# LayerNorm, gates and decays batch by batch, key norms from transposed keys, and scaling from one side in a gated delta rule kernel

## The chip, the cores and the metric

The kernel runs on one core of one Trainium2 chip. Its time is the device time of one execution in microseconds (us). Inputs and output are float32. TensorE is called PE below, VectorE DVE, ScalarE ACT, GpSimd POOL and SyncE SP (SP issues most DMAs, ACT some).

## The reference

A layer of gated delta rule attention, times a gate from a small ternary feed-forward network, with a residual. Four batches of 512 rows of 256 channels, 16 heads in 4 groups with one key and value head for each group, 128 channels for each head.

```
xn    = layernorm(x)                                   # 4 x 512 x 256
qkv   = silu(causal_conv4(xn @ qkv_w.T))               # 24 tiles of 128 channels
q, k  = l2norm(q) / sqrt(128), l2norm(k)
alpha = exp(log_sigmoid(xn @ gk_w.T) / 16);  beta = sigmoid(xn @ b_w.T)      # one for each row and head
for t:  S = S * alpha_t
        S = S + outer(k_t, (v_t - k_t @ S) * beta_t)
        o_t = q_t @ S
s = (rmsnorm(o) * out_norm_w * silu(xn @ g_w.T)) @ o_w.T
f = ternary(w3) @ (sigmoid(ternary(w1) @ xn) * (ternary(w2) @ xn))
out = x + s * silu(f)
```

## The kernel before, in words

**Tasks.** A task n (NI = 16 of them) is one batch (n // 4) and one group of four heads (n % 4). The 512 rows of a batch are four chunks (c = 0 to 3) of 128 rows. Inside a chunk the recurrence becomes matrix products with the inverse of a triangular matrix; between chunks a state S (128 x 512, four heads) is carried.

**Front stages of a task** (they run one pass ahead): P0 to P5 project key, value and four query tiles, four matmuls each; ACT copies the tile twice (`conv_start`), DVE adds three taps (Ca, Cb, Cc) and, after a tanh on ACT, makes the SiLU (H0 gives the transposed keys KT, H1 the transposed values VT, H2 to H5 the queries). G0 to G3 project the output gate. TK and TV transpose keys and values on PE. SK: ACT squares KT, four matmuls against a column of ones sum the squares (`stats_k` on PE), DVE adds the epsilon and POOL raises to -0.5 (`norm_k`, result rk). GR is the Gram matrix of the keys, one 128 x 128 block for each chunk; ACT scales its rows by rk (`gram_scaled`, stage GS), PE transposes it (`gram_t`, GT), and DVE scales the other side and masks it (`gram_cols`). E0 to E3 make decays between rows (PE, then exp on ACT). BB0 to BB3 (`build_b`, DVE, two instructions each) multiply the two into the triangular matrices BP. SQ sums the query squares, QK and QR weigh queries.

**The inverse.** SP writes the 32 x 32 diagonal blocks of BP to DRAM and reads them back in another layout (`blocks_out`), POOL inverts them in 62 small multiplications and subtractions (IV0 to IV2, lines 1050 and 1053), SP writes and reads the result back (`store_inverses`, `place_inverses`) into U. In the next pass Lt (DVE, four 32 x 32 transposes) and Lc, Ld, Le, Lf (PE, then ACT or DVE) widen the inverse from 32 to 128 rows. Ra, Rb, Rc, Rd are the recurrence of a chunk; the last chunk's three (Ra3, Rb3, Rc3) run another pass later, with the output stages FN, FS, OT, OUT.

**Passes.** `bodies` runs 18 passes k = -1 to 16. Each engine has a written order of stages (`ORDER`, lines 76 to 90), and executes them strictly in that order. In pass k, front stages are of task k+1, the L and R stages of task k. `before=` names functions that run once, in pass -1, in front of a stage. PE's results of the front stages go through a ring of three PSUM banks (`ring`, `wait_bank`): a use waits until the use three places earlier was read (`FREED`).

**Ahead of the passes** stands a first block: load all of x, bn_stats of 16 tiles, one Newton square root for all of them (`rsqrt_steps`), scale 16 tiles, transpose them on PE and copy them to xnT. Only at its end do the passes begin: `scalars` projects both gates of all 16 tiles, `log_sigmoids`, `cumsums`, `decays`, `transpose_rows` and `row_splits` make the decays of all four batches, in front of P0, P2, SK (PE), P0, H0 (ACT) and Ca0, Cc0, Ca1 (DVE). SP stores the split rows with four DMAs and reads back those of the first task (`row_parts`), which E0 needs. POOL clears T32, X32, X64, HX, GX, acc, T64 and U in the first block.

Of the kernel before, what the change touches and what calls it, by code (L numbers as in the profile page):

```python
# [147 lines left out]

RSQRT_STEPS = 3 + 3 * NEWTON


def rsqrt_steps(dve, sem, done, x, h, y, t):


    dve.wait_ge(sem, done)
# [1126 lines left out]
```

## Time and profile before

| | us |
|---|---|
| median of 3 runs (1236.5 to 1238.34) | 1236.89 |
| the profiled execution | 1229.84 |
| its span, first to last instruction | 1228.0 |
| PE busy in the span | 1153.3 |
| DVE, POOL, ACT busy | 804.8, 642.9, 610.5 |

The profile is of one execution, and its own time stands beside its span. A busy PE is read together with its idle time: matmuls are pipelined, so the cost of a group of matmuls is the distance from its start to the start of the next group, not its own length. Columns of the rows further down are explained where they first appear.

### The profile page before, as it was taken

The page shows a single profiled execution, that of the slowest core. Times are in us where ns is not written, and L with a number is a line of the kernel's source. Part 1 is how long each engine was busy: PE and PEld are TensorE (multiplying, and loading weights), DVE is VectorE, ACT ScalarE, POOL GpSimd, SP SyncE. Part 2 cuts the span into 40 slices and gives each one's busy share as a digit, 9 for nine tenths or more (in the row PEclk, how much of TensorE's full clock was granted, in tenths as well). Part 3 has the DMA queues.
Part 4 walks back from the last instruction along what each step waited for, and adds up shares of the span by engine and source line. Part 5 has one row for each costly group of instructions (what it writes and reads, how often), then busy time and mean ns, then how long its engine had stood idle before and what let it go on. Part 6 is the DMA issues. An engine that isn't in the chain of part 4 may idle for free. (4 is left out here: it accounts for less than half of the span.)

```text
span 1228.0 us, 21471 instructions
## 1 busy us (share of the span) xinstructions
PE 1153.3 (94%) x7202; PEld 839.4 (68%) x7202; DVE 804.8 (66%) x1622; ACT 610.5 (50%) x1269; POOL 642.9 (52%) x1231
## 2 busy tenths in 40 slices
PE   3776999999999999999999999999999999788998
PEld 2543667676768686777777777767777767675665
DVE  6453758686858585858585858686867676464433
ACT  1342546464647473737374747464646565322111
POOL 5035465656564747383838383747474756551400
PEclk9677989999999999999999999999999999999999
DMA  3111111212121211212121211222111211300111
GB/s 105 55 52 44 53 45 53 62 53 63 53 62 53 59 56 52 64 48 67 46 52 53 62 53 45 70 46 69 45 53 48 56 48 52 106 18 5 39 47 47
DMA packets 99096, 66.26 MB, mean 54 GB/s; under 512 B 76528, under 2 KB 84016, under 8 KB 98992
## 3 DMA queue, kind: packets, MB, share of 16 engines
q1 hardware_dynamic: 87643, 44.01, 13.2%
q10 hardware_dynamic: 11349, 20.93, 5.6%
q8 instruction: 57, 0.93, 0.3%
q14 instruction: 47, 0.39, 0.1%
HBM read 54.03 MB, written 10.88 MB: 53 GB/s over the span
## 5 line engine op out<-in xcount | busy, mean ns | idle before, releaser
L441 PE MATMUL bank<-xnT,wt 128*128 128x512 f32 x640 | 310.5, 614 | 18.7 <-ACT gr L706 10.3
L1050 POOL TENSOR_TENSOR blkt<-blkU,blkB 128x126 f32<-128x126 f32 (+22 forms) x496 | 195.3, 394 | 95.8 <-DMA blkB<-diag 58.2
L798 DVE SCALAR_TENSOR_TENSOR taps<-taps,cwt 128x511 f32<-128x511 f32 (+2 forms) x288 | 217.9, 761 | 21.7 <-ACT taps L652 17.1
L1053 POOL TENSOR_TENSOR blkU<-blkU,blkt 128x126 f32<-128x126 f32 (+22 forms) x496 | 209.8, 423 | 38.9
L441 PEld LDWEIGHTS bank<-xnT,wt 128*128 128x128 f32 x640 | 116.2, 196 | 119.9 <-issue 97.0
L519 PE MATMUL bank<-wot,OT 128*128 128x256 f32 x512 | 128.0, 395 | 0.0
L674 ACT ACTIVATE th<-bank 128x512 f32<-128x512 f32 x64 | 38.2, 597 | 145.5 <-PE bank L441 145.5
L519 PEld LDWEIGHTS bank<-wot,OT 128*128 128x128 f32 x512 | 96.3, 198 | 12.1 <-issue 0.5
L1059 POOL TENSOR_TENSOR rk<-kx,nhalf 128x4 f32<-128x4 f32 x16 | 16.3, 1018 | 166.7 <-DVE kx L826 166.7
L846 DVE SCALAR_TENSOR_TENSOR PT<-bank,rk,PT 128x512 f32<-128x512 f32 x64 | 48.0, 750 | 77.5 <-PE bank L503 77.5
L1079 POOL TENSOR_TENSOR Kh<-Kn,wk 128x512 f32<-128x512 f32 x48 | 50.2, 1048 | 92.0 <-PE bank L604 86.3
L594 PE MATMUL bank<-RY,PT 128*128 128x128 f32 x512 | 93.6, 280 | 0.0
L1072 POOL TENSOR_TENSOR fo<-fx,nhalf 128x16 f32<-128x16 f32 x16 | 53.1, 3318 | 60.5 <-DVE fx L920 60.5
L757 ACT ACTIVATE OB<-OB,fo 128x128 f32<-128x128 f32 x256 | 81.2, 390 | 1.1 <-POOL fo L1072 0.3
L592 PE MATMUL bank<-S,QT 128*128 128x128 f32 x384 | 76.8, 282 | 2.0 <-ACT RY L728 2.0
L664 ACT ACTIVATE th<-taps 128x512 f32<-128x512 f32 x96 | 60.4, 630 | 35.3 <-DVE taps L798 35.1
L483 PEld LDWEIGHTS bank<-cs,sqr 128*128 128x128 f32 x512 | 66.1, 196 | 15.9 <-issue 14.8
L594 PEld LDWEIGHTS bank<-RY,PT 128*128 128x128 f32 x512 | 74.5, 193 | 1.1
L1036 POOL TENSOR_TENSOR QT<-QT,gr 128x512 f32<-128x512 f32 x48 | 60.9, 1270 | 27.3 <-ACT gr L706 27.3
L651 ACT COPY taps<-bank 128x512 f32<-128x512 f32 x96 | 55.6, 579 | 37.5 <-PE bank L441 22.0
L592 PEld LDWEIGHTS bank<-S,QT 128*128 128x128 f32 x384 | 61.1, 193 | 17.6 <-issue 13.9
L912 DVE TENSOR_REDUCE so<-o 128x4 f32<-128x512 f32 x64 | 43.4, 679 | 42.2 <-ACT o L751 42.1
(186 smaller groups left out, 2270.7 us busy)
## 6 DMA issues: line engine op xcount, KB each, us to landing
wt<-in_wa ACTq DMA_DIRECT2D x31, 512.0 KB, 3.5
wot<-in_wo SPq DMA_DIRECT2D x16, 512.0 KB, 3.5
blkB<-diag SPq DMA_DIRECT2D x16, 512.0 KB, 3.9
diag<-BP SPq DMA_DIRECT2D x64, 64.0 KB, 2.0
blkU<-in_cst SPq DMA_DIRECT2D x16, 256.0 KB, 2.7
tri_d<-blkU SPq DMA_DIRECT2D x16, 256.0 KB, 2.0
U<-tri_d SPq DMA_DIRECT2D x128, 32.0 KB, 2.1
wt<-in_wa ACTq DMA_DIRECT2D x15, 256.0 KB, 2.9
```

What stands on the lines that cost most here:

```text
L441: mm = pe.matmul(bank(name)[:, :], wt[:, t if t < 6 else t - 4, kk, :], xnT[:, kk, bass.ds((n // NG) * SEQ, SEQ)], start=(kk == 0), stop=( ...
L483: mm = pe.matmul(bank("SQ0")[:, 4 * c + h:4 * c + h + 1], sqr[c % 2][:, h * P:(h + 1) * P], cs[:, C_ONES:C_ONES + 1], start=True, stop=True)
L519: mm = pe.matmul(bank(f"OUT{c}")[:, 0:D], OT[c % 2][:, h * P:(h + 1) * P], wot[:, h, :], start=(h == 0), stop=(h == HG - 1))
L592: pe.matmul(bO[:, h * P:(h + 1) * P], heads(QT[p], c)[:, h, :], S[:, h * P:(h + 1) * P], start=True, stop=False)
L594: mm = pe.matmul(bO[:, h * P:(h + 1) * P], heads(PT[p], c)[:, h, :], RY[:, h * P:(h + 1) * P], start=(c == 0), stop=True)
L651: act.copy(xr[t % 2][:, :], bank(f"P{t}")[:, :])
L664: act.activation(th[t % 2][:, :], cacc[t % 2][:, :], ACT.Tanh, scale=0.5).then_inc(C["th"].sem, 1)
L757: last = act.activation(o, o, ACT.Identity, scale=fo[:, 4 * c + h:4 * c + h + 1])
L798: dve.scalar_tensor_tensor(a[:, d:SEQ], b[:, 0:SEQ - d], cwt[:, t, 3 - d:4 - d], a[:, d:SEQ], ALU.mult, ALU.add).then_inc(C["conv"].sem, 1)
L1036: pool.tensor_tensor(q, q, gr[:, :], ALU.mult).then_inc(C["qt"].sem, 1)
L1050: pool.tensor_tensor(t, col, row, ALU.mult).then_inc(sub.sem, 1)
L1053: pool.tensor_tensor(u, u, t, ALU.subtract).then_inc(sub.sem, 1)
```

## The change

**LayerNorm and decays in two sets.** Set 0 is batch 0, set 1 is batches 1 to 3. The first block loads x of batch 0 first, makes its statistics (`center`), its inverse deviation in one pow on POOL (`deviations`), scales and transposes it, and then makes the statistics of the other 12 tiles. Loads of the first weights and taps move into it, some of them to ACT's queue. The scaling, transposes and copies of batches 1, 2, 3 (`scale_rows`, `x_transposes`, `x_copies`) and the gates and decays of set 1 are put between stages of pass -1. The clearing of U, T64 and acc moves to POOL's first SK. SP stores one block of rows ahead of `row_parts`, and the other three after `blocks_out(0)`, ahead of `store_inverses(0)`.

**Key norms.** The key square now comes from the bank that TK filled (rows of chunk c in the partitions), so a DVE `tensor_reduce` sums it; the four matmuls of SK are gone. POOL adds the epsilon, takes the pow, and makes rk squared (rk2) and an inverse norm times one half (ik).

**One-sided scaling.** `gram_cols` reads the unscaled Gram bank and scales only by rk2; `gram_scaled` (ACT) and `gram_t` (PE) are gone. In exchange the values are divided by the norm (`v_rows`: four activations with ik, in place of one mul), the evicted solution is scaled back by rk (`rb`: activation with a scale, in place of a copy), and `ra` scales by eG itself (sR is gone).

**Orders.** All four orders are new; POOL runs SK and FN ahead of Rk0. The ring has 33 places in place of 36.

```
 ORDER = dict(
     pe="""
-        P0 Ra3 P1 Rb3 P2 Rc3 SK Lc0 TK E0 Ld0 E1 E2 GR Le0 TV P3 GT Lf0 Lc1 E3 P4 Rb0 OT0 P5 Rd0 Ld1
-        Rc0 OT1 OUT0 Le1 Ra1 OT2 OUT1 Rb1 QR1 Lf1 Rc1 OT3 G0 Rd1 OUT2 G1 G2 SQ0 Ra2 SQ1 SQ2 OUT3 SQ3
-        G3 Rb2 QK0 QK1 Rc2 QK2 QR2 QK3 QR3 Rd2""".split(),
+        Ra3 P0 P1 Rb3 P2 Rc3 TK E0 E1 Lc0 P3 Ld0 E2 GR Le0 TV E3 Lf0 Lc1 Rb0 P4 Ld1 Rd0 OT0 P5 Rc0
+        OT1 OUT0 Ra1 OT2 OUT1 Le1 OT3 Rb1 G0 Lf1 G1 Rc1 SQ0 Rd1 SQ1 OUT2 Ra2 SQ2 SQ3 QK0 QK1 QR1
+        OUT3 Rb2 QK2 QK3 Rd2 QR2 Rc2 G2 G3 QR3""".split(),
     act="""
-        P0 P1 Rb3 H0 SK P2 Rc3 Lc0 TK E0 H1 Ro3 E1 E2 GS Le0 P3 TV Lf0 E3 FS0 Rb0 H2 Lc1 FS1 P4 H3
-        FS2 Rc0 P5 Le1 FS3 Rb1 H4 QR1 H5 G0 SQ0 SQ1 Rc1 G1 G2 Lf1 SQ2 Ro0 SQ3 Ro1 G3 Rb2 Rc2 Ro2 QR2
-        QR3""".split(),
+        P0 P1 Rb3 H0 P2 TK Rc3 Lc0 Ro3 H1 E0 E1 E2 P3 Le0 E3 H2 Lf0 TV Lc1 Rb0 FS0 P4 FS1 H3 FS2 Rc0
+        P5 FS3 Le1 Rb1 H4 Ro0 H5 SQ0 SQ1 G0 Rc1 G1 SQ2 Lf1 SQ3 Ro1 QR1 Rb2 Rc2 Ro2 QR2 G2 G3 QR3""".split(),
     dve="""
-        Ra3 Ca0 Cb0 Cc0 Ca1 H0 Lt Cb1 Cc1 SK Ld0 H1 Rs3 Ca2 Cb2 FN Cc2 GT BB0 BB1 BB2 BB3 Ca3 OT0 H2
+        Ra3 Ca0 Cb0 Cc0 Ca1 H0 Cb1 Lt Cc1 SK Ca2 H1 Ld0 Rs3 Cb2 FN Cc2 GT BB0 BB1 BB2 BB3 H2 Ca3 Cb3
...
     pool="""
-        Rk0 SK Rk1 FN Rk2 IV0 IV1 IV2 QR1 QR2 QR3""".split())
+        SK FN Rk0 Rk1 Rk2 IV0 IV1 IV2 QR1 QR2 QR3""".split())
...
+        SETS = ((0, 1), (1, 3))
+        def center(dve, j):
...
+        def deviations(pool, j):
+            b0, nb = SETS[j]
+            pool.wait_ge(s_ln, LN[j] + 8 * nb + 1)
+            ts = slice(4 * b0, 4 * (b0 + nb))
+            pool.tensor_tensor(ry[:, ts], vx[:, ts], nhalf[:, 0:4 * nb], ALU.pow).then_inc(s_pow, 1)
+        def scale_rows(dve, b):
+            dve.wait_ge(s_pow, 1 + (b > 0))
+            for t in range(4 * b, 4 * b + 4):
+                dve.tensor_scalar(X[t], X[t], mv[:, 2 * t:2 * t + 1], ry[:, t:t + 1], ALU.subtract, ALU.mult).then_inc(s_ln, 1)
+        def x_transposes(pe, b, to):
+            pe.wait_ge(s_ln, rows_scaled(b))
+            if b > 1:
+                pe.wait_ge(s_xte, 2 * b)
+            for kk in range(KD):
+                for j in range(4):
+                    mm = pe.transpose(to[kk][:, j * P:(j + 1) * P], X[4 * b + j][:, kk * P:(kk + 1) * P], ident)
+                mm.then_inc(s_xt, 1)
...
-                def gram_t(n, p, _):
-                def stats_k(n, p, _):
...
-                       before=dict(P0=scalars, P2=cumsums, SK=transpose_rows),
+                       before=dict(P0=lambda: scalars(0), P2=lambda: cumsums(0), TK=lambda: transpose_rows(0),
+                                   G0=lambda: x_transposes(pe, 1, (bX, bZ)), G1=lambda: x_transposes(pe, 2, (bX, bZ)),
+                                   SQ0=lambda: x_transposes(pe, 3, (bX, bZ)), SQ1=lambda: scalars(1), QK2=lambda: cumsums(1),
+                                   G2=lambda: transpose_rows(1)),
...
-                def gram_scaled(n, p, _):
...
                 def k_rows(n, p, _):
                     wait(act, C["tkp"], n, 1)
+                    wait(act, C["sqp"], n - 1, 4)
+                    act.activation(sqr[1][:, :], bank("TK0")[:, :], ACT.Square).then_inc(C["sk"].sem, 1)
...
-                    act.mul(Vn[p][:, :], bank("TV0")[:, :], 0.5).then_inc(C["vn"].sem, 1)
+                    for c in range(NC):
+                        last = act.activation(Vn[p][:, c * P:(c + 1) * P], bank("TV0")[:, c * P:(c + 1) * P], ACT.Identity,
+                                              scale=ik[p][:, c:c + 1])
...
-                    act.copy(RY[:, :], bY[:, :]).then_inc(C["ye"].sem, 1)
+                    act.activation(RY[:, :], bY[:, :], ACT.Identity, scale=rk[p][:, c:c + 1]).then_inc(C["ye"].sem, 1)
...
-                       before=dict(P0=softplus, H0=decays),
+                       before=dict(P0=lambda: softplus(0), H0=lambda: decays(0), SQ0=lambda: x_copies(act, 1, (bX, bZ)),
+                                   SQ1=lambda: x_copies(act, 2, (bX, bZ)), G1=lambda: x_copies(act, 3, (bX, bZ)),
+                                   SQ3=lambda: softplus(1), QR2=lambda: decays(1)),
...
-                    dve.tensor_scalar(kx[:, :], bank("SK0")[:, 0:NC], 4e-6, None, ALU.add).then_inc(C["nk"].sem, 1)
+                    dve.tensor_reduce(kx[:, :], heads(sqr[1]), AX.X, ALU.add).then_inc(C["nk"].sem, 1)
...
-                        last = dve.scalar_tensor_tensor(gr[:, c * P:(c + 1) * P], bank("GT0")[:, c * P:(c + 1) * P],
-                                                        rk[p][:, c:c + 1], cs[:, C_STR:C_STR + P], ALU.mult, ALU.mult)
+                        last = dve.scalar_tensor_tensor(gr[:, c * P:(c + 1) * P], bank("GR0")[:, c * P:(c + 1) * P],
+                                                        rk2[p][:, c:c + 1], cs[:, C_STR:C_STR + P], ALU.mult, ALU.mult)
...
-                       before=dict(Ca0=log_sigmoids, Cc0=decays, Ca1=row_splits), after=ffn,
+                       before=dict(Ca0=sigmoids, Cc0=lambda: decays(0), Ca1=lambda: row_splits(0), Cc2=lambda: scale_rows(dve, 1),
+                                   Ca3=lambda: scale_rows(dve, 2), Cb3=lambda: scale_rows(dve, 3), SQ3=lambda: log_sigmoids(1),
+                                   QK2=lambda: log_gates(1), QK3=lambda: decays(1), G2=lambda: row_splits(1)), after=ffn,
...
-                    pool.tensor_tensor(rk[p][:, :], kx[:, :], nhalf[:, 0:NC], ALU.pow).then_inc(C["kn_"].sem, 1)
+                    pool.tensor_scalar(ku[:, :], kx[:, :], 4e-6, None, ALU.add).then_inc(C["ku"].sem, 1)
+                    wait(pool, C["ku"], n, 1)
+                    pool.tensor_tensor(rk[p][:, :], ku[:, :], nhalf[:, 0:NC], ALU.pow).then_inc(C["kn_"].sem, 1)
...
+                    pool.tensor_tensor(rk2[p][:, :], rk[p][:, :], rk[p][:, :], ALU.mult).then_inc(C["kn_"].sem, 1)
+                    pool.tensor_scalar(kq[:, :], kx[:, :], 4e-6, 0.5, ALU.add, ALU.mult).then_inc(C["ku"].sem, 1)
+                    wait(pool, C["ku"], n, 2)
+                    pool.tensor_tensor(ik[p][:, :], kq[:, :], rk[p][:, :], ALU.mult).then_inc(C["kn_"].sem, 1)
                     pool.tensor_tensor(by(wk[p][:, :]), by(wK[:, g]), r, ALU.mult).then_inc(C["ks_"].sem, 1)
-                    pool.tensor_tensor(by(sR[p][:, :]), by(eG[:, g]), r, ALU.mult).then_inc(C["ks_"].sem, 1)
...
                 for n in range(NI):
                     blocks_out(n, n % 2)
+                    if n == 0:
+                        sp.wait_ge(s_split[1], 5)
+                        for b in range(1, 4):
+                            sp.dma_start(rows[b * P:(b + 1) * P], rowp[1][:, b - 1]).then_inc(s_rows, 16)
+                        sp.wait_ge(s_late, 4)
                     if n >= 2:
                         out_weights(n - 1)
                     store_inverses(n)
```

## Rows read from the trace of the kernel before

**Rows 1.** Stretches: length, busy of PE, PEld, DVE, ACT, POOL; granted clock, DMA share, GB/s.
```profile
100.00:120.00 20.00, 10.41 (x35) 5.34 (x35) 6.54 (x10) 5.75 (x10) 9.99 (x21) 0.72 0.17 42
...
180.00:1000.00 820.00, 817.66 (x5382) 606.55 (x5380) 590.55 (x1173) 472.51 (x992) 483.99 (x949) 0.99 0.20 56
```

**Rows 2.** Waits of PE, 180 to 1000 us: waiter, releaser, total, times, longest.
```profile
PE bank L466 <- DVE VT L816: 0.8, 2, 0.4
```

**Rows 3.** Timeline, PE, one steady pass: start, length, instruction, shapes, count.
```profile
305.66 0.95 PE L474 MATMUL bank<-cs,sqr 128*128 128x1 f32 x8
306.54 1.15 PE L533 MATMUL bank<-T,BP 128*64 128x64 f32 x16
...
314.45 0.60 PE L457 MATMUL bank<-cs,VT 128*128 128x128 f32 x4
314.98 1.15 PE L555 MATMUL bank<-U,X 128*64 128x64 f32 x16
```

**Rows 4.** Timeline, LayerNorm up to the first projection.
```profile
4.99 5.92 DVE L290 BATCH_NORM_STATS2 SG<-QT 128x6 f32<-128x256 f32 x16 [4.99 <-DMA QT<-in_x]
...
12.01 1.11 DVE L297 TENSOR_SCALAR sqr<-SG 128x16 f32<-128x16 f32 x1
...
17.47 5.26 DVE L302 TENSOR_SCALAR QT<-QT,SG,sqr 128x256 f32<-128x256 f32 x16
...
27.18 0.69 DVE L307 COPY xnT<-bank 128x512 f32<-128x512 f32 x1 [0.85 <-PE bank L322]
...
28.49 12.23 PE L612 MATMUL bank<-BP,xnT 128*128 128x32 f32 x64 [1.35 <-PEq L248]
...
40.54 5.35 PE L441 MATMUL bank<-xnT,wt 128*128 128x512 f32 x8
```

**Rows 5.** Timeline, gates and decays of pass -1.
```profile
43.32 1.28 ACT L765 ACT_TABLE_LOAD   x1
44.62 0.63 ACT L765 ACTIVATE SG<-SG 128x512 f32<-128x512 f32 x1
...
54.86 0.68 DVE L816 SCALAR_TENSOR_TENSOR KT<-th,taps 128x512 f32<-128x512 f32 x1
```

**Rows 6.** Timeline, first triangular matrices and their inverse, next pass's Lt and matrices.
```profile
69.97 0.42 DVE L858 TENSOR_TENSOR BP<-PT,gr 128x256 f32<-128x256 f32 x1
...
78.13 0.74 POOL L1050 TENSOR_TENSOR blkt<-blkU,blkB 128x31 f32<-128x31 f32 x1 [18.10 <-DMA blkB<-diag]
...
106.35 0.23 POOL L1053 TENSOR_TENSOR blkU<-blkU,blkt 128x16 f32<-128x16 f32 x1
...
116.90 0.69 DVE L865 STREAM_TRANSPOSE T<-U 32x512 f32<-32x512 f32 x1
...
132.12 0.42 DVE L858 TENSOR_TENSOR BP<-PT,gr 128x256 f32<-128x256 f32 x1
```

**Rows 7.** Timeline, DVE, steady passes: Lt and the last half of BB3.
```profile
242.13 0.69 DVE L865 STREAM_TRANSPOSE T<-U 32x512 f32<-32x512 f32 x1
304.41 0.69 DVE L865 STREAM_TRANSPOSE T<-U 32x512 f32<-32x512 f32 x1
318.66 0.42 DVE L858 TENSOR_TENSOR BP<-PT,gr 128x256 f32<-128x256 f32 x1
635.50 0.42 DVE L858 TENSOR_TENSOR BP<-PT,gr 128x256 f32<-128x256 f32 x1
684.89 0.70 DVE L865 STREAM_TRANSPOSE T<-U 32x512 f32<-32x512 f32 x1 [0.50 <-DMA U<-tri_d]
```

**Rows 8.** Groups of instructions: busy us, mean ns, idle before and releaser.
```profile
L912 DVE TENSOR_REDUCE so<-o 128x4 f32<-128x512 f32 x64 | 43.4, 679 | 42.2 <-ACT o L751 42.1
L798 DVE SCALAR_TENSOR_TENSOR taps<-taps,cwt 128x511 f32<-128x511 f32 (+2 forms) x288 | 217.9, 761 | 21.7 <-ACT taps L652 17.1
L1059 POOL TENSOR_TENSOR rk<-kx,nhalf 128x4 f32<-128x4 f32 x16 | 16.3, 1018 | 166.7 <-DVE kx L826 166.7
```

**Rows 9.** Weight DMAs of line 375, from issue to landing.
```profile
DMA to landing us min/median/max: 2.6/3.4/4.6
```

More of the change, by code:

```diff
@@ new lines, in attention_kernel, with scratch @@
+        SETS = ((0, 1), (1, 3))
+        bst, mv, vx, ry = (KT[1][:, lo:hi] for lo, hi in ((0, 96), (96, 128), (128, 144), (144, 160)))
+        c0, bgs = SG[1][:, 0:C_END - C_ALL], SG[1][:, C_END - C_ALL:C_END - C_ALL + 64].rearrange("p (k o) -> p k o", k=KD)
+        def scratch(t, at, *widths):
+            views = []
+            for w in widths:
+                views.append(t[:, at:at + w])
+                at += w
+            return views
+        sig = [scratch(QT[1], 1536, *(4 * [128])), scratch(QT[1], 0, *(4 * [384]))]
@@ new lines, in rows_scaled, with x_copies @@
+        def rows_scaled(b):
+            return 13 if b == 0 else 13 + 25 + 4 * b
+        def x_transposes(pe, b, to):
[6 more added lines that the diff above has]
+                mm.then_inc(s_xt, 1)
+        def x_copies(act, b, to):
+            for kk in range(KD):
+                act.wait_ge(s_xt, 2 * b + kk + 1)
+                act.copy(xnT[:, kk, b * SEQ:(b + 1) * SEQ], to[kk][:, :]).then_inc(s_xte, 1)
@@ L255, in _ @@
+        C["outp"].start = 1
+        for name, per in dict(wkv=1, wq=1, wg=1, cl=1, wol=1, rowl=3, dgw=4, dgr=1, eye=1, tuw=1, ur=8).items():
+            C[name] = Count(sem(name + "_dma"), per, 16)
+        with nc.Block() as block:
             @block.sync
@@ L451, in gram @@
                     mm.then_inc(C["grp"].sem, 1)
-                def gram_t(n, p, _):
-                    wait(pe, C["gh"], n, 1)
-                    wait_bank(pe, "GT0", n)
-                    for c in range(NC):
-                        mm = pe.transpose(bank("GT0")[:, c * P:(c + 1) * P], gsb[:, c * P:(c + 1) * P], ident)
-                    mm.then_inc(C["gtp"].sem, 1)
                 def rows_of(src, ready, k, name, done):
@@ L468, in rows_of @@
                     return go
-                def stats_k(n, p, _):
-                    wait(pe, C["sq"], n, 1)
-                    wait_bank(pe, "SK0", n)
-                    for c in range(NC):
-                        mm = pe.matmul(bank("SK0")[:, c:c + 1], sqr[1][:, c * P:(c + 1) * P], cs[:, C_ONES:C_ONES + 1],
-                                       start=True, stop=True)
-                    mm.then_inc(C["stat"].sem, 1)
                 def stats_q(n, p, c):
-                    wait(pe, C["sq"], n, 2 + c)
+                    wait(pe, C["sq"], n, 1 + c)
                     if c == 0:
@@ L676, in gate_tanh @@
                         weights(act, n + 1, "wq", 2, 6)
-                def gram_scaled(n, p, _):
-                    wait(act, C["kn_"], n, 1)
-                    wait(act, C["grp"], n, 1)
-                    wait(act, C["tvp"], n, 1)
-                    for c in range(NC):
-                        last = act.activation(gsb[:, c * P:(c + 1) * P], bank("GR0")[:, c * P:(c + 1) * P], ACT.Identity,
-                                              scale=rk[p][:, c:c + 1])
-                    last.then_inc(C["gh"].sem, 1)
                 def k_rows(n, p, _):
                     wait(act, C["tkp"], n, 1)
+                    wait(act, C["sqp"], n - 1, 4)
+                    act.activation(sqr[1][:, :], bank("TK0")[:, :], ACT.Square).then_inc(C["sk"].sem, 1)
                     wait(act, C["kh"], n - 2, 3)
@@ new lines, in log_gates @@
+                def log_gates(j):
+                    nb = SETS[j][1]
+                    zs, na, ez, spl = sig[j]
+                    dve.wait_ge(s_log[j], 1)
+                    dve.scalar_tensor_tensor(spl, zs, 0.0, ez, ALU.min, ALU.subtract).then_inc(s_zc[j], 1)
+                    dve.wait_ge(s_zc[j], 3)
+                    sv = spl.rearrange("p (b c o) -> p b c o", b=nb, c=NC)
+                    for b in range(nb):
+                        for dst, o, f in ((gates[j][0], 0, 1.0 / 16.0), (gates[j][1], 16, 1.0)):
@@ L1116, in place_inverses @@
                             sp.dma_start(dst, src).then_inc(C["ur"].sem, 16)
[L1118 to L1125 removed]
+                sp.wait_ge(s_split[0], 5)
+                sp.dma_start(rows[0:P], rowp[0][:, 0]).then_inc(s_rows, 16)
+                sp.wait_ge(s_rows, 16)
                 row_parts(sp, 0)
```

359 lines of the change are left out of this document (182 added, 177 removed).

## The prediction

> **What bounds the kernel now.** I read the stretches first, to see where PE is full and where it isn't. From 180 to 1000 us PE is busy 817.66 of 820 us; in 100 to 120 us it is busy 10.41 of 20 [rows 1]. Then the list of waits says whether that full stretch hides stalls: PE waited 0.8 us in it [rows 2]. So in the passes PE's own instruction stream is the bound, and a matmul group taken from it shortens a pass, as long as nothing else comes late. Third, the timeline of the start: PE's first projection begins at 40.54 us [rows 4], BB3 of task 0 ends at 70.39, the inverse runs on POOL from 78.13 to 106.58, and Lt of task 0 starts at 116.90 [rows 6]. There a chain through DVE, SP and POOL is the bound, not PE.
>
> A second loop stands close to PE's. In a steady pass Lt starts at 304.41 and BB3 ends at 319.08, 14.7 us later [rows 7]. From BB3's end through the DMAs, the inverse and its placement to the next Lt it took 48.97 us where Lt did wait for it (635.92 to 684.89, wait 0.50) [rows 7]. Together 63.6 us.
>
> I cut the kernel at the end of BB3: task 0 (70.39), task 1 (132.54) [rows 6], then 14 passes to task 15, then a tail in which nothing changes but scalings.
>
> **The start, up to BB3 of task 0.** Before, bn_stats took 5.92/16 = 0.37 us a tile from 4.99 [rows 4]. Now 4 tiles: 1.5, aggregates and the epsilon 0.6 to 1.5 (line 297 alone took 1.11), the pow 1.02 [rows 8], scaling 4 x 5.26/16 = 1.3; that is 9.6 to 10.5. PE and ACT transpose and copy batch 0 while DVE does 12 more tiles (4.4) with their aggregates (about 1) and epsilon: block end at 15.2 to 17.0, plus 0.6 as between DVE's last copy (27.87) and line 612 (28.49) [rows 4]. I take PE at 16.5. `scalars(0)` is 16 of 64 matmul records, 12.23/4 = 3.1 us, so P0 starts at 19.6 in place of 40.54: **20.9 us earlier**. POOL's clears (8 us) move behind this and lie beside DVE and PE.
>
> From P0 to KT (H0) it was 15.0 us (40.54 to 55.54) [rows 4, 5]. Eight matmuls of P0 and P1 took 5.35; at half clock they take about 6.9, since `cumsums` now stands behind matmuls that follow more idle time. Gates, decays and splits are a quarter as wide, which saves about 2.5 on DVE and ACT. One microsecond is left: KT at 33.6.
>
> From KT to the end of BB3 it was 14.85 us. Gone: three of four row stores (about 1.3), scaled Gram and PE transposes (about 1.7). New: a reduce (0.68 [rows 8]) and `scale_rows(1)` (1.3) in DVE's line ahead of GT; these lie beside PE, which has E0, E1, P3, E2, GR to do. PE's GR is last there, 9.3 us after KT at half clock; GT and BB follow. That gives BB3's end at 46.7 us, **23.7 us earlier** than 70.39.
>
> **From there to BB3 of task 1: something is given back.** The inverse chain itself would end at 46.7 + 7.74 + 28.45 = 82.9 [rows 6]. But pass -1 now also holds 24 of 32 x transposes, 48 of 64 records of `scalars` and all decays of set 1, in PE's, DVE's and ACT's lines, and they are a serial chain: P5, its ACT copies (54.7), the gate weights (about 4 us [rows 9]), G0, transposes of batch 2 after H5 and copies of batch 1 (62), batch 3 (67), `scalars(1)` at 68: 48 records are 9.2 us at the rate of rows 4 and half that at full clock, so 73 to 77; DVE 1.5, ACT two activations and a table load 2.4 (the load is 1.28 of it [rows 5]), SQ3 to QK1 and `log_gates` 5, `cumsums`, another table load, `decays` 4, `row_splits` five instructions 2.8: 90 to 94. SP waits for that split, issues three row stores (1.3), and only then the store of the inverse, which has been ready since 82.9. Inverse end to Lt was 10.3 us [rows 6]; from SP's 91 to 95 it is 9.3 or so: **Lt of task 0 at 102** (100 to 104), 14.9 earlier. PE had 9.6 us of idle time between 100 and 120 us [rows 1] that hides part of the added work, and hides no more than that. From Lt to BB3 I save another 1.6 us (next part): 16.5 us at BB3 of task 1. Bounds of this term: 10 (all at 1.2 GHz, every load on the chain) and 23.7 (set 1 wholly hidden).
>
> **One pass.** It is 62.3 us long, from Lt at 242.13 to Lt at 304.41 [rows 7]. SK cost PE 306.54 - 305.66 = 0.88 us, GT 314.98 - 314.45 = 0.53 us [rows 3]: 1.41 removed, nothing added. Then what is late next? I lay the new orders side by side with durations of the steady passes, zero at Ra3. P0 now stands behind Ra3, so the chain P0, ACT 1.2, three taps at 0.75, tanh, H0, Cb1 gives Lt at 8.3. Its second half is done at 9.8, where PE wants Lc0 at 9.65: 0.15 lost. GR wants the bank that E1's exp frees, behind Lc0, Ro3, H1, E0 on ACT: 0.15. Le0 wants DVE's Ld0, which now stands behind Cc1, the reduce (0.68, was 0.16), Ca2 and H1, done at 15.3, wanted at 15.0: 0.3. Lf0 wants ACT's Le0: 0.1. Together 0.7. The four new values activations, rb's scale (+0.02 each) and POOL's three more small instructions end before anyone asks: Vn is for the next pass, ACT and POOL are idle for a third of the time. So a pass gains 1.41 - 0.7 = 0.7 us; bounds 0 (the waits eat all) and 1.41 (none appears). I take the middle because each of these waits is a few tenths, the size of the errors of such a table. DVE's span from Lt to BB3 becomes 4 Lt, 4 taps, reduce, H1, Ld0, Rs3, FN, GT, BB = 13.1 us against 14.7, so the loop is 13.1 + 48.97 = 62.0 at worst, 60.6 or so usually, against PE's 61.6. It binds now and then by tenths.
>
> A rule of the notes speaks against the set-1 chain. After line 765's load (43.32 + 1.28 = 44.60) the activation starts at 44.62 [rows 5]; nothing else is paid. The Trainium skill, page "ScalarE: Activation LUTs", section "What ACT_TABLE_LOAD costs", adds a drain to each load, about 2.66 us for a switch. By it the two further switches would cost 2.8 us more and the sum would come out at 1213.5. The trace doesn't agree with the drain, and I go by it.
>
> **Sum.** 16.5 + 14 x 0.7 = 26.3 us. From the profiled execution, 1229.84, that is 1203.5; the median of the runs is 7.05 above that execution, so **1210.6**.
>
> **Rivals.**
> - *A. PE's saving is kept whole.* For it: PE waited 0.8 us in 820 [rows 2], so these orders can be laid without waits. Against: the tight places above. 16.5 + 14 x 1.41 = 36.2: 1200.7.
> - *B. The waits eat it.* If Le0 and Lc0 come 0.7 later than I think (DVE carries more in front of Ld0), a pass stays at its length and only the start counts: 1220.4. Against: DVE's part of the loop gets shorter, not longer.
> - *C. Slower: the loop Lt, BB3, inverse, Lt takes over.* Place: DVE between Lt and BB3, where H1, Ld0, GT and BB3 each wait on another engine. It decides from the point where loop and idle are above PE's 62.3 by 1.2 us a pass, that is 14 x 1.2 = 16.8, the gain of the start. Since it is 62.0 with the slowest return path seen, DVE has to lose 1.5 us or more there in every pass; at 2 us it is 64.0, 14 x 1.7 = 24 against 16.5: 1244. For it: the return path did bind at 684.89 [rows 7]. Against: that needs the worst return path always. A like case with the same sign: P2 waits for weights whose DMA now is issued after G3's tanh at the very end of the pass. PE does QR3, Ra3, P0, P1, Rb3 meanwhile (5.4 us), the DMA needs 0.7 + 0.4 + 3.4, at most 4.6 [rows 9]: about a microsecond of slack, so I count it into C's chance.
> - *D. The start doesn't come earlier as a whole.* If set 1 ends only at 101 us, Lt is at 112: 5 + 9.8 = 15 us, 1222.
>
> **How the numbers follow.** Forecast 0.42, A 0.24, B 0.17, D 0.07, C 0.10. Low end: the start at its best bound less some, with A: 1195; B at a poor start 1226. Range 1195 to 1226, leaving out C and corners. Within 0.2% (2.5 us) is about what a measurement of this kernel can tell from no change. Faster 0.88, same 0.03, slower 0.09.
>
> **What would show it.** P0 of task 0 at 19 to 21 us, BB3's end at 45 to 49; POOL's last inverse instruction at 82 to 85 and then an SP store that waits until 91 to 95; Lt at 100 to 104. In the passes: 61.6 us from Lt to Lt, small PE waits on Lc0, Le0 and GR, none before Rb0 or P2. The prediction is wrong if PE shows no such waits (A), if they sum to 1.4 (B), if DVE waits for U in most passes (C), or if set 1 isn't what SP waits for.

## The result, and the profile after

| us | before | after |
|---|---|---|
| median of 4 runs each | 1236.7 (1234.78 to 1238.34) | 1224.41 (1223.62 to 1227.6) |
| profiled execution / its span | 1229.84 / 1228.0 | 1223.62 / 1221.7 |
| ratio of the times | | 0.9906 [0.9879, 0.9933] |

The change makes the kernel 12.3 us faster where 26.3 were forecast. With the three cuts of the prediction, in the two profiled executions:

| us | before | after | difference | forecast |
|---|---|---|---|---|
| end of BB3 of task 1 | 132.54 | 123.29 | -9.25 | -16.5 |
| BB3 of task 1 to BB3 of task 15, 14 passes | 880.40 | 881.12 | +0.72 | -9.8 |
| from there to the end of the span | 215.06 | 217.29 | +2.2 | 0 |

The sum is -6.3. The medians are 12.3 apart because the profiled execution of before was 7 us under its median and that of after only 0.8 under its own. Most executions of before show a lower granted clock than the profiled one (below, at e9). So the start gave a good half of its forecast, and the passes, mean to mean, nothing.

The stretches of after (length, busy of PE, PEld, DVE, ACT and POOL with counts, granted clock, DMA share, GB/s), beside [rows 1]:

```profile
0.00:100.00 100.00, 63.58 (x223) 40.35 (x223) 54.42 (x131) 36.88 (x68) 53.15 (x97) 0.80 0.24 73
100.00:180.00 80.00, 69.67 (x431) 46.73 (x432) 52.16 (x100) 38.81 (x74) 38.06 (x83) 0.91 0.18 45
180.00:1000.00 820.00, 805.60 (x5244) 577.68 (x5242) 618.14 (x1176) 471.14 (x979) 497.92 (x989) 1.00 0.21 56
1000.00:1221.00 221.00, 200.12 (x1123) 141.09 (x1121) 109.35 (x215) 66.03 (x147) 76.04 (x114) 0.98 0.14 44
```

PE is busy 805.60 of the 820 us in which it was busy 817.66 before. The time that SK and GT gave back was there, and it became idle time. What it waited for, in after's list of PE waits, 180 to 1000 us (waiter, releaser, total, times, longest):

```profile
PE bank L496 <- ACT gr L719: 10.7, 13, 1.5
PE bank L548 <- DVE U L896: 2.1, 13, 0.2
```

Against 0.8 us before [rows 2] and one further wait of 0.2. L496 is the bank of QR3, behind ACT's exponential for QR2; L548 is Le0, which I had expected. In a loop that has something else as its bound, a wait like the first shows only where the pass pauses. The bound shows on DVE, from Lt to BB3 in one steady pass of after (timeline: start, length, instruction):

```profile
297.96 0.69 DVE L883 STREAM_TRANSPOSE T<-U 32x512 f32<-32x512 f32 x1
...
300.88 0.75 DVE L813 SCALAR_TENSOR_TENSOR taps<-taps,cwt 128x509 f32<-128x509 f32 x1
301.55 0.68 DVE L842 TENSOR_REDUCE kx<-sqr 128x4 f32<-128x512 f32 x1
...
307.11 1.13 DVE L849 SCALAR_TENSOR_TENSOR gr<-bank,rk,cs 128x128 f32<-128x128 f32 x4
...
309.67 0.42 DVE L873 TENSOR_TENSOR BP<-PT,gr 128x256 f32<-128x256 f32 x1
310.00 1.26 DVE L874 TENSOR_TENSOR BP<-PT,gr 128x256 f32<-128x256 f32 x1
311.19 1.26 DVE L873 TENSOR_TENSOR BP<-PT,gr 128x256 f32<-128x256 f32 x1
...
360.84 0.69 DVE L883 STREAM_TRANSPOSE T<-U 32x512 f32<-32x512 f32 x1
```

And POOL's timeline of after in the same microseconds (a bracket is the idle time before, and what ended it):

```profile
302.32 0.66 POOL L1102 TENSOR_SCALAR ku<-kx 128x4 f32<-128x4 f32 x1 [9.83 <-DVE kx L842]
303.06 1.32 POOL L1104 TENSOR_TENSOR rk<-ku,nhalf 128x4 f32<-128x4 f32 x1
...
306.45 3.38 POOL L1120 TENSOR_TENSOR fo<-fx,nhalf 128x16 f32<-128x16 f32 x1 [1.04 <-DVE fx L938]
309.80 2.37 POOL L1127 TENSOR_TENSOR Kh<-Kn,wk 128x512 f32<-128x512 f32 x2
```

Six of the eight BB instructions take 0.42 us, the two that meet POOL's products for Kh (line 1127) take 1.26. From the Lt at 297.96 to the end of BB3 it is 14.82 us instead of the forecast 13.1, and the next Lt stands 62.88 after the last. The loop closes: Lt to BB3 14.82, to the start of the inverse 7.66, the inverse 29.54, its end to the next Lt 10.82, together 62.84, and that is the pass, in 11 of the 14 within 0.05 us. The way back of 10.82 us can be followed in the timeline of the pass before: the inverse ends at 287.15, POOL weighs the first query tile (stage QR1) behind it until 288.36, ACT's exponential for the next one waits for that (288.48), PE's QR3 waits for the bank that the exponential frees (289.13), and behind QR3 stand Ra3 and P0 (290.43), ACT's copies (292.46), four taps (293.67), H0, a tap and Lt (297.96).

I call this **theory L**: in after, the loop Lt, BB3, inverse, Lt binds the passes; PE's saved 1.41 us turns into waiting, and two BB instructions beside the Kh products are what makes the loop long. Its main rival is that the PE wait itself is the cause (the place of QR2 and QR3 in PE's line). For the start the theory is that what stands ahead of the store of the inverses in SP's queue makes it late.

### The profile page after: what moved, and what is told of

It reads as the page before. It is cut to its first block and busy times, and to the rows that moved or that the text cites. A ratio compares the mean times of both kernels' runs of the same rounds, so it can differ in the third digit from the quotient of the medians.

```text
span 1221.7 us, 21117 instructions
## 1 busy us (share of the span) xinstructions
PE 1139.0 (93%) x7014; PEld 805.9 (66%) x7014; DVE 834.1 (68%) x1619; ACT 612.9 (50%) x1265; POOL 665.2 (54%) x1281
## 3 DMA queue, kind: packets, MB, share of 16 engines
q1 hardware_dynamic: 87211, 43.21, 13.5%
## 5 line engine op out<-in xcount | busy, mean ns | idle before, releaser
L454 PE MATMUL bank<-xnT,wt 128*128 128x512 f32 x640 | 306.7, 611 | 11.2 <-DMA wt<-in_wa 10.4
L813 DVE SCALAR_TENSOR_TENSOR taps<-taps,cwt 128x511 f32<-128x511 f32 (+2 forms) x288 | 227.8, 800 | 22.5 <-ACT taps L668 18.5
L1090 POOL TENSOR_TENSOR blkU<-blkU,blkt 128x126 f32<-128x126 f32 (+22 forms) x496 | 205.1, 414 | 38.9
L517 PE MATMUL bank<-wot,OT 128*128 128x256 f32 x512 | 124.1, 385 | 0.0
L1102 POOL TENSOR_SCALAR ku<-kx 128x4 f32<-128x4 f32 x16 | 10.6, 662 | 161.8 <-DVE kx L842 161.8
L836 DVE SCALAR_TENSOR_TENSOR SG<-th,bank 128x512 f32<-128x512 f32 x64 | 42.5, 684 | 76.0 <-ACT th L690 76.0
L719 ACT ACTIVATE gr<-bank 128x512 f32<-128x512 f32 x48 | 28.6, 597 | 126.9 <-PE bank L496 84.4
L746 ACT COPY OB<-bank 128x512 f32<-128x512 f32 x64 | 37.4, 585 | 78.0 <-PE bank L598 78.0
L1127 POOL TENSOR_TENSOR Kh<-Kn,wk 128x512 f32<-128x512 f32 x48 | 54.4, 1146 | 37.3 <-PE bank L611 37.3
L924 DVE SCALAR_TENSOR_TENSOR S<-S,dec,bank 128x128 f32<-128x128 f32 x128 | 36.0, 344 | 56.2 <-issue 28.9
```

The source lines that it names most:

```text
L454: mm = pe.matmul(bank(name)[:, :], wt[:, t if t < 6 else t - 4, kk, :], xnT[:, kk, bass.ds((n // NG) * SEQ, SEQ)], start=(kk == 0), stop=( ...
L517: mm = pe.matmul(bank(f"OUT{c}")[:, 0:D], OT[c % 2][:, h * P:(h + 1) * P], wot[:, h, :], start=(h == 0), stop=(h == HG - 1))
L813: dve.scalar_tensor_tensor(a[:, d:SEQ], b[:, 0:SEQ - d], cwt[:, t, 3 - d:4 - d], a[:, d:SEQ], ALU.mult, ALU.add).then_inc(C["conv"].sem, 1)
L1090: pool.tensor_tensor(u, u, t, ALU.subtract).then_inc(sub.sem, 1)
L1127: pool.tensor_tensor(heads(Kh[c % 2]), k, each(wk[p][:, 4 * c:4 * c + 4]), ALU.mult).then_inc(C["kh"].sem, 1)
```

## The experiments

The four runs e1 to e4 had before at a median of 1236.02 on the same chip, e5 to e8 at 1237.5, e9 to e11 at 1238.49. The kernel after was not run again beside them: where a run is said to be so much under after, it is against 1224.41, with before at 1236.7 in that set.

### POOL's order alone (e1)

```
-        SK FN Rk0 Rk1 Rk2 IV0 IV1 IV2 QR1 QR2 QR3
+        Rk0 SK Rk1 FN Rk2 IV0 IV1 IV2 QR1 QR2 QR3
```

> The changed kernel with POOL's order as before (Rk0 SK Rk1 FN Rk2), nothing else. Theory L (loop): a pass of the changed kernel is the closed loop Lt, BB3, inverse, first query product, bank of QR3, P0, Lt = 62.84 us, and two of BB's eight DVE instructions take 1.26 us in place of 0.42 because POOL's two Kh products now lie beside them. Without that the loop is 61.2 and PE becomes the bound again at about 62.0: 14 x 0.85 = 12 us less than the changed kernel, about 1212; all BB instructions 0.42; PE's wait before QR3 gone. Theory P (the pass is PE's stream with a few stalls of its own, as predicted): POOL's order changes nothing, 1224, and PE's wait stays.

Measured: 1214.85 (1211.61 to 1221.35), 0.9834 [0.9792, 0.9876] of before, 9.6 us under after. Lt to BB3 is 13.79, the passes 61.5 or 62.0 (two are 62.4), all BB instructions are back at 0.42, and PE's waits at QR3's bank fell to 1.1 us in all. One line of POOL's order gives back 1.03 us between Lt and BB3 in every pass, and the wait at QR3 goes with it without an edit of PE's order. I had expected 1212 and a span without any collision; 13.79 is still 0.65 above the 13.14 of that (see e5).

### PE's order near the wait (e2)

```
-        ... Rd2 QR2 Rc2 G2 G3 QR3
+        ... Rd2 G2 Rc2 QR2 G3 QR3
```

> The changed kernel with G2 and QR2 exchanged in PE's order, so that QR3's bank is freed by G2's gate and the wait on QR2's exponential moves to P0, about 1.1 us later in PE's line. Theory L: the loop through POOL gets 0.9 to 1.1 us shorter, passes 61.9 to 62.0 us: about 1212 to 1214, with the slow BB instructions still there. Theory P: unchanged, 1224, or slower by the new order. A third way: the loop closes through the DMAs of the inverse instead (Lt then waits for U) and only part of it comes.

Measured: 1246.58 (1244.42 to 1253.66), 1.0099 [1.0062, 1.0136]. A miss: the wait didn't go, it grew and changed its releaser. PE's list of waits in e2:

```profile
PE bank L496 <- DVE SG L836: 22.8, 12, 2.3
```

QR3's bank now hangs on G2's gate, which ACT and DVE make behind QR2's exponential. The path from the end of the inverse to Lt became 11.74 us (10.82 in after) and the pass 63.68. I had treated PE's place as free and had not followed the bank ring through the other engines' lines. But the loop's rule held: 0.9 more on the return path, 0.84 more in the pass. One pass of e2 (65.8 us) also has a half-clock stretch of PE, right behind a wait of 2.26 us.

### Row stores behind the placing of the inverses (e3)

```
                     if n == 0:
-                        sp.wait_ge(s_split[1], 5)
-                        for b in range(1, 4): sp.dma_start(rows[...], rowp[1][:, b - 1]) ...
                         sp.wait_ge(s_late, 4)
                     store_inverses(n)
                     place_inverses(n, n % 2)
+                    if n == 0: (the same wait and three stores)
```

BB0 of task 1 waits for these stores, since it writes into the same buffer.

> The changed kernel with the three row stores of set 1 behind place_inverses(0) on SP in place of ahead of store_inverses(0) (BB0 of task 1 waits for them). In the changed kernel the finished inverse waits on SP until 96.0 us. If that is the late wait of the start, the store goes out at about 83, U lands by 95, Lt of task 0 starts at about 103 where DVE reaches it, 5 us earlier: 1219. If the start is bound by the work of set 1 on PE, DVE and ACT itself, Lt moves by less than 1 us and the time stays at 1224.

Measured: 1221.33 (1218.69 to 1225.71), 0.9876 [0.9837, 0.9915], 3.1 us under after. SP's queue in after, and then in e3:

```profile
94.62 1.30 SPq L1181 DMA_DIRECT2D rows<-BP  x3
96.03 0.39 SPq L1160 DMA_DIRECT2D tri_d<-blkU  x1
101.34 5.21 SPq L1170 DMA_DIRECT2D U<-tri_d  x8
```

```profile
87.21 0.34 SPq L1162 DMA_DIRECT2D tri_d<-blkU  x1
89.25 5.21 SPq L1172 DMA_DIRECT2D U<-tri_d  x8
97.47 1.29 SPq L1189 DMA_DIRECT2D rows<-BP  x3
```

In after the store of the inverse, ready since 83.46, is issued at 96.03 behind the row stores, and lands 5.3 us later, while it takes 2.0 in e3 and in before. In e1, e2, e4, e6, e8 and e10, which have the same queue, it takes 4.2 to 6.3. The three row stores (96 KB each) and the 512 KB of weights that ACT issues at 95.12 are under way at that time; which of the two slows it wasn't tried apart. Lt of task 0 starts at 108.06 in after behind a wait of 5.10, and at 105.72 in e3 without one, directly behind H0 and a tap. So with SP out of the way DVE's own line, with the decays of set 1 in it, is next. That line was 2.8 us later in e3 than in after (the last split starts at 96.89 instead of 94.04); PE's half-clock stretches of the start lie differently in each execution, and whether they are the cause wasn't tried. So 2.3 us of the queue's 5.1 came through at Lt. At the end of BB3 of task 1 e3 is 4.5 us ahead of after (118.76 against 123.29), since Lt to BB3 took 13.0 in this pass instead of 15.2.

### Both orders together (e5)

Theory L says that the two edits lie in different places and add.

> The kernel after with both edits that helped alone: POOL's order Rk0 SK Rk1 FN Rk2, and the row stores of set 1 behind the placing of the inverses of task 0. Theory L (the loop Lt, BB3, inverse, Lt sets the pass; the start is set by what stands ahead of the store of the inverses on SP's queue): the two lie in different places and add. POOL's order gave 1224.4 - 1214.9 = 9.5, the stores gave about 3; so 1211 to 1212, Lt of task 0 at 105 to 108, passes of 61.9. Rival (what one gives the other takes, since the later clock and waits even out): 1214 to 1216.

Measured: 1209.71 (1205.12 to 1214.22), 0.979 [0.9754, 0.9825]. They add: 14.7 us under after, where the two alone gave 9.6 and 3.1. In e5 the end of BB3 of task 1 is at 118.09, 14.45 earlier than before, where 16.5 was forecast. The groups of BB's two lines on DVE, 180 to 1000 us (busy, mean ns, idle before), first in after and then in e5:

```profile
L873 DVE TENSOR_TENSOR BP<-PT,gr 128x256 f32<-128x256 f32 x53 | 33.2, 626 | 1.3
L874 DVE TENSOR_TENSOR BP<-PT,gr 128x256 f32<-128x256 f32 x52 | 32.6, 628 | 0.0
```

```profile
L875 DVE TENSOR_TENSOR BP<-PT,gr 128x256 f32<-128x256 f32 x54 | 22.6, 419 | 1.2
L876 DVE TENSOR_TENSOR BP<-PT,gr 128x256 f32<-128x256 f32 x54 | 22.5, 417 | 0.0
```

The means of 0.63 us are two levels mixed, 0.42 and 1.26. In e5 they are gone. One of the products now meets a tap instead, in DVE's timeline and in POOL's of e5:

```profile
670.23 1.40 DVE L813 SCALAR_TENSOR_TENSOR taps<-taps,cwt 128x510 f32<-128x510 f32 x1
```

```profile
670.04 1.04 POOL L1129 TENSOR_TENSOR Kh<-Kn,wk 128x512 f32<-128x512 f32 x1
```

The tap is 0.74 alone. That is the 0.65 by which 13.79 is still above 13.14.

### P0 ahead of Ra3 (e6)

```
-        Ra3 P0 P1 Rb3 P2 ...          (and POOL's order as in e1)
+        P0 Ra3 P1 Rb3 P2 ...
```

> The kernel after with POOL's order Rk0 SK Rk1 FN Rk2 and PE's pass opening with P0 Ra3 instead of Ra3 P0. The return path of the loop, from the end of the inverse over QR3 and P0 to Lt, was 10.82 us in nearly every pass with Ra3 ahead of P0. Theory L: P0 0.9 us earlier makes the return path 9.9 to 10.4, the loop 61.0, and PE's own 61 us then bind: 14 passes x 0.5 to 0.9 = 7 to 12 under the 1214.9 of POOL's order alone, 1203 to 1208. Rival (PE sets the pass and the loop only follows it): the path gets shorter, the pass doesn't, 1213 to 1216; or Ra3 behind P0 lets Lc0 or Rb3 come late and the gain is under 0.2 us a pass.

Measured: 1226.4 (1221.34 to 1238.54), 0.9928 [0.9898, 0.9958], 11.6 over e1. A miss of both. PE's waits in e6:

```profile
PE bank L454 <- DVE SG L836: 18.7, 13, 4.1
```

P0's bank is three places behind G2's in the ring and is freed by G2's gate on DVE, so P0 did not come earlier: it starts 1.95 us after the start of ACT's exponential for QR2 in e6 (547.62 after 545.67) as in after (290.43 after 288.48). With Ra3 in front of it PE had something to do meanwhile; now Ra3 comes behind it, and DVE's part of Ra3, which stands ahead of the taps in DVE's line, waits for it. DVE's timeline of e6:

```profile
550.47 1.13 DVE L908 SCALAR_TENSOR_TENSOR RY<-bank,eG,Vn 128x128 f32<-128x128 f32 x4 [1.80 <-PE bank L569]
```

The return path grew from 10.82 to 11.46 us, the passes to 62.2 or 62.7 (one is 67.7: there PE waits 4.10 us and then runs for a while at half clock). Both edits of PE's order (e2, e6) hit the ring of three banks. The time follows the loop again.

### POOL's new order in the kernel before (e7)

```
-        Rk0 SK Rk1 FN Rk2 IV0 IV1 IV2 QR1 QR2 QR3
+        SK FN Rk0 Rk1 Rk2 IV0 IV1 IV2 QR1 QR2 QR3
```

> The kernel before with one thing of the change: POOL's order SK FN Rk0 Rk1 Rk2. Theory L, in reverse: the two products for Kh now stand beside DVE's BB group, two of its eight products take about 1.2 us instead of 0.42, Lt to BB3 becomes 14.7 + 1.0 to 1.7 = 15.7 to 16.4, the loop 64 to 65 against PE's 62.3, and the time rises by 14 x 1 to 1.7, to 1250 to 1260. Rival (the products' place matters only in the kernel after, because there PE leaves less room): Lt to BB3 changes and the time stays within 3 us of 1236.

Measured: 1246.17 (1238.63 to 1249.99), 1.0075 [1.005, 1.01]. The sign is as forecast, the size is less. Lt to BB3 is 15.7 to 16.4 us in most passes (14.67 before), as expected; the passes have a mean of 63.8 (the profiled execution has four half-clock stretches in them, as before has), while 64 to 65 was expected, because the return path got shorter by some tenths (9.6 to 9.8). PE waits 7.9 us for ACT's gr, 1.0 before for anything. The rival is out: the place of the Kh products costs in the kernel before too.

### Square sums twice, in SQ3 (e4) and in SQ1 (e8)

Each adds PE work where after has slack, to see whether PE's load sets the pass.

```
-                    for h in range(HG):
+                    for h in list(range(HG)) * (2 if c == 3 else 1):     # e8: c == 1
```

> The changed kernel with the four matmuls of SQ3 issued twice: 0.43 to 0.86 us more PE work in every pass, the size of SK's that the change removed, ahead of the place where PE waits 0.85 us for a bank. Theory L: hidden in that wait, less than 4 us in total (the start counts once), 1225 to 1228. Theory P: 16 x 0.43 to 0.86 = 7 to 14 us more, 1231 to 1238.

> The kernel after with the four one-column matmuls of SQ1, which stand between Rd1 and OUT2, done twice (the same work as in the run with SQ3's matmuls twice, 0.95 us at most). There the longest unbroken row of one-column matmuls grew from 1.8 to 2.7 us and half-clock stretches followed in nine passes. If the unbroken row of light matmuls brings the stretches, here it stays at 1.8 and there are none: passes of 62.8, 1223 to 1227. If any further PE work does it (PE fuller than before), stretches as often as there, and 1238 to 1245.

Measured: e4 1242.26 (1237.66 to 1245.68), 1.0048 [1.0023, 1.0072]; e8 1236.96 (1228.37 to 1245.1), 0.9999 [0.9969, 1.0028]. Neither theory had these numbers. In both, the undisturbed passes are 62.76 us, as in after: the work is hidden, which is L's part. But nine passes of e4 take 64.1 to 64.8 and seven of e8 take 64.2 to 65.9, and in each of them PE runs for a while at a granted clock of 0.5 (1.2 GHz). For e8 I had said that there would be none. The PE timeline of e8 shows what I overlooked:

```profile
521.72 0.95 PE L481 MATMUL bank<-cs,sqr 128*128 128x1 f32 x8
522.53 1.14 PE L611 MATMUL bank<-RY,Kh 128*128 128x128 f32 x8
523.50 1.84 PE L481 MATMUL bank<-cs,sqr 128*128 128x1 f32 x16
525.21 3.36 PE L517 MATMUL bank<-wot,OT 128*128 128x256 f32 x8
```

The last row is 1.97 us at full clock. PE's timeline of before has the same row of stages, with the same end:

```profile
343.88 0.95 PE L483 MATMUL bank<-cs,sqr 128*128 128x1 f32 x8
344.69 1.10 PE L569 MATMUL bank<-S,KT 128*128 128x512 f32 x2
345.63 1.84 PE L483 MATMUL bank<-cs,sqr 128*128 128x1 f32 x16
347.33 3.42 PE L519 MATMUL bank<-wot,OT 128*128 128x256 f32 x8
```

Before has four such passes between 180 and 1000 us (behind 345.6, 471.9 and twice more), each of 63.96 us instead of 62.28; after has none. The row stands in every pass of before, so it is not enough by itself; why four passes have a stretch and the others none stays open. So e8 had rebuilt by accident what the new order had taken apart: a square sum, one group, two square sums. That is **theory D**: one-column matmuls close together bring the half clock, and the change's order of PE, which spreads them, was worth something by itself. Before e9 this was only argued.

### The square sums of before apart (e9), and dense work in their place (e10)

```
-        SQ0 Ra2 SQ1 SQ2 OUT3 SQ3 G3          (e9: PE's order of before)
+        SQ0 Ra2 SQ1 OUT3 SQ2 SQ3 G3
```

> The kernel before with OUT3 moved between SQ1 and SQ2, so that PE's line reads SQ0 Ra2 SQ1 OUT3 SQ2 SQ3 G3 in place of SQ0 Ra2 SQ1 SQ2 OUT3 SQ3 G3. No work is added or taken. In the kernel before, each half-clock stretch inside the passes begins right behind SQ0, Ra2 (1.1 us) and sixteen records of SQ1 and SQ2 (1.84 us); in the run with SQ1's matmuls twice the same row stood again, and the stretches too; in the kernel after only one group stands there and they are absent. Theory D (one-column matmuls close together bring them): here none or one in the 13 passes between 180 and 1000 us, all passes 62.3, and 1229 to 1232 in place of 1237. Rival (they come by the total of light work or by chance): four or so as before, and 1235 to 1239.

In e10 QK1's product (512 columns) is done twice in after, into the same bank.

```
+                    if c == 1:
+                        pe.matmul(bank(f"QK{c}")[:, :], KT[p][:, ...], QT[p][:, ...], start=True, stop=True)
                     pe.matmul(bank(f"QK{c}")[:, :], KT[p]...
```

> The kernel after with the 512-column product of QK1 done twice: 0.9 us more of PE work in each pass, as the square sums twice added, but dense. Theory D and L together: PE has 1.2 us of waiting in each pass of the kernel after, so the work is hidden, passes stay at 62.8, no half-clock stretches, 1223 to 1227. Rival (any further PE work lowers the clock or lengthens the pass): 1235 to 1240.

Measured: e9 1230.67 (1225.95 to 1235.61), 0.994 [0.9921, 0.9958], 7.8 us under before with no work taken; e10 1227.55 (1223.11 to 1232.35), 0.993 [0.9906, 0.9954], whose interval holds the 0.9906 of after; it is 0.5 above the range that I had given, with passes of 62.7 to 62.8 in 11 of 13. Neither has a half-clock stretch between 200 and 1000 us. The other executions agree for e9: the mean granted clock of a run has a median of 0.973 in its nine runs and of 0.964 in the fourteen of before beside them (the profiled before has 0.968, the four runs of after 0.974). PE's timeline of e9, OUT3 at its normal 1.97:

```profile
281.75 0.95 PE L483 MATMUL bank<-cs,sqr 128*128 128x1 f32 x8
282.56 1.10 PE L569 MATMUL bank<-S,KT 128*128 128x512 f32 x2
283.51 0.95 PE L483 MATMUL bank<-cs,sqr 128*128 128x1 f32 x8
284.32 1.97 PE L519 MATMUL bank<-wot,OT 128*128 128x256 f32 x8
286.13 1.84 PE L483 MATMUL bank<-cs,sqr 128*128 128x1 f32 x16
```

The stretches and the median came out as D says (1230.67 where 1229 to 1232 was expected). That all passes would be 62.3 did not: six are 63.1 to 64.1. In them the inverse starts 8.1 to 9.4 us after BB3 instead of 7.5 to 7.8. Before has this too, in passes without a stretch. SP's queue of before in a short pass and in a long one:

```profile
574.04 0.43 SPq L1099 DMA_DIRECT2D blkU<-in_cst  x1
575.56 0.57 SPq L1101 DMA_DIRECT2D blkB<-diag  x1
...
638.00 0.43 SPq L1099 DMA_DIRECT2D blkU<-in_cst  x1
640.75 0.57 SPq L1101 DMA_DIRECT2D blkB<-diag  x1
```

The reload of the blocks is issued 2.75 us behind the one ahead of it instead of 1.5. What it waits for is the landing of the four block stores ahead of it, as SP's list of waits in before says (180 to 1000 us):

```profile
SPq L1101 <- DMA diag<-BP: 18.0, 13, 2.6
```

These stores land 1.9 to 3.6 us after their issue, and in the long passes the last of the four is the late one (after 638.00 it lands at 640.73, in the short pass at 575.55). What makes it late is not settled. Because of these passes the profiled execution of e9 (1232.11) is not faster than that of before (1229.84), which was 7 us under its median; the gain of e9 rests on the runs' times and their interval, and the absence of the stretches on the trace.

### The last tap behind BB3 (e11)

If L is right, what leaves DVE between Lt and BB3 shortens the pass until PE binds. On top of e5:

```
-   dve  ... Cb2 FN Cc2 GT BB0 BB1 BB2 BB3 H2 Ca3 Cb3
+   dve  ... Cb2 FN GT BB0 BB1 BB2 BB3 Cc2 Ca3 H2 Cb3
-   act  ... P3 Le0 E3 H2 Lf0 TV Lc1 Rb0 FS0 P4
+   act  ... P3 Le0 E3 Lf0 TV Lc1 Rb0 H2 FS0 P4
```

> The run with both orders, and with DVE's last tap of chunk 2 (Cc2) behind BB3 instead of ahead of GT; H2's tanh moves behind Rb0 on ACT, and H2 behind Ca3 on DVE. Theory L: Lt to BB3 falls by that tap, from 13.8 to 13.1, the loop to 60.9, and then PE's own 61.1 us bind: passes of 61.1 to 61.3 in place of 61.75, 1200 to 1205 in place of 1209.7. Rival (PE bound already): nothing is gained, 1208 to 1211; or H2's later end is felt at P4's copy, which needs the buffer, and a pass gets longer.

Measured: 1200.97 (1193.98 to 1202.53), 0.9686 [0.9661, 0.9712] of before. Lt to BB3 is 13.10, every pass from task 2 to task 14 is 61.33. The stretch and the only wait of PE left, in e11:

```profile
180.00:1000.00 820.00, 815.30 (x5353) 595.32 (x5380) 615.50 (x1213) 483.53 (x1013) 501.77 (x1011) 1.00 0.22 58
```

```profile
PE bank L548 <- DVE U L898: 2.1, 13, 0.2
```

Lt now comes 11.1 us behind the inverse's end instead of 10.82, so the loop has some slack: PE is the bound again, at 0.95 us under before's clean pass of 62.28. This version is 23.4 us faster than after. Against e5 the medians are 8.7 apart; the 14 passes from BB3 to BB3 hold 4.9 of that in the two profiled executions (61.53 a pass against 61.88), and the rest lies outside what the edit was meant for and within what the runs of e5 scatter (1205.12 to 1214.22).

## Why the prediction was right or wrong, point by point

**The bound before: right, but read from clean passes only.** PE did bind them at 62.28 us. I took that length for all 14, while their mean was 62.89, through four half-clock passes and two late reloads. They stood in the same trace: the stretch from 180 to 1000 us has a clock of 0.99 [rows 1], and I passed over the missing hundredth. It was worth 14 x 0.61 = 8.5 us of the profiled time, if all of it is theirs.

**The start: right to BB3 of task 0.** P0 at 20.40 (19.6 forecast), end of KT at 33.5 (33.6), end of BB3 at 45.72 (46.7), end of the inverse at 83.46 (82.9), the last split at 94.6 (91 to 95). What failed is the step from SP's last wait to Lt, taken over at 9.3 us from a queue that had nothing else in it: the store's landing took 5.3 us instead of 2.0, and Lt came at 108.06 instead of 102, 13.5 us behind SP's wait and not 9.3. e3 shows that this was the queue, and that DVE's own line would have allowed 103.0 in after (H0 at 101.60, a tap at 102.21 and then only the wait of 5.10). Lt to BB3 in this pass took 15.2 us, 1.6 were to be saved and 0.4 were.

**The table loads: right.** After has two further loads in the set-1 chain, each of 1.28 us. The activation behind the first starts 0.01 us after it, and the one behind the second waits for PE anyway.

**PE's saving of 1.41 us a pass: right in size, not in use.** PE's busy time fell from 817.66 to 805.60, while the clean pass went from 62.28 to 62.84. With the loop out of the way (e11) the pass is 61.33, so 0.95 was kept, more than the forecast 0.7. Of the four small waits that I laid in, only Le0 is there, with 0.16 instead of 0.3.

**"DVE's span from Lt to BB3 becomes 13.1": the step that failed.** The list of instructions and their lengths was right: the sum of after's rows without the collision is 14.82 - 2 x 0.84 = 13.14. What it left out is that POOL's order had been changed with it. I looked at POOL's added instructions, found that they "end before anyone asks", and never laid POOL's timeline beside DVE's. With SK and FN ahead of Rk0 and Rk1, the Kh products start behind FN's pow of 3.38 us, exactly when DVE is at its BB instructions. Collisions with POOL made the loop 1.7 us longer, to 62.84, and it took the place of PE's 61.3. The new order line is 1.03 us of that (e1). The other 0.65 stand with either order, since with the old one a Kh product meets a tap; so 13.1 would not have been reached by the old line alone. The trace of before held the sign, in the very pass of [rows 7]: POOL's product, and H1 on DVE beside it, which takes 0.69 elsewhere (at 690.88):

```profile
310.60 1.04 POOL L1079 TENSOR_TENSOR Kh<-Kn,wk 128x512 f32<-128x512 f32 x1
311.05 1.14 DVE L816 SCALAR_TENSOR_TENSOR VT<-th,taps 128x512 f32<-128x512 f32 x1
```

The rule that bears on it: the Trainium skill, page "SBUF — State Buffer", section "SBUF: two separate sides", says that VectorE and GpSimd share a port pair, which an operation with two SBUF inputs and a GpSimd operation reading SBUF take in turn, each for its whole length. The trace agrees: a BB of 0.42 us becomes 1.26 where it meets a product of 1.04, and is 0.42 again where it doesn't (e1, e5).

**Rival C was the mechanism, at a smaller price.** I gave it 0.10, with the condition that DVE lose 1.5 us between Lt and BB3. It lost 1.7. But I had set the loop's other part at the longest return seen, 48.97 us [rows 7]; in after it is 48.02, so the loop is 62.84 and not 63.8 or 64, and the start's gain stayed above it. Against the 60.6 that I gave as usual, 1.7 of the 2.2 us are the collisions and the rest is the return, which takes 10.82 us in after and 9.8 in before, less what the inverse is shorter (29.5 against 30.3). I had looked for the loss in waits for other engines, and there are none: it is in the lengths of the instructions.

**The passes, mean to mean: +0.05 instead of -0.7.** It is the sum of two effects of opposite sign: the loop adds 0.56 to the clean pass (62.84 against 62.28), and the stretches and late reloads (0.61 a pass in before's trace) almost vanish. The second is in no term of the prediction. e9, which has it almost alone, is 7.8 us under before, so a good part of the measured 12.3 may be this gain: an estimate, since after was not run with before's row of square sums. As far as it is, it was luck that the kernel came out this much faster. Of the tail's +2.2: until 5 us before the end, after has two half-clock stretches of PE in it and before one, and 7 us more at half clock; whether that is the cause wasn't tested.

## What to carry to other kernels

Lay the timelines of two engines that share something beside one another, not only each engine's sum: here one line of an order, with no work in it, cost 9.6 us, and one tap moved past BB, with its tanh, gave 5 to 9 (e11 against e5: 4.9 in the passes, 8.7 in the medians). When the bound engine is relieved, work out the next loop with the lengths that its instructions will have in their new company, and ask of each queue what else will be in it at the new time. A wait in the list names the place where a loop pauses: moving it by PE's order twice made the kernel slower, while shortening the loop elsewhere made it go.
